# Attention heads of a decoder kernel paired across 32-row groups of TensorE

## The chip, the cores and the metric

The kernel runs on all eight cores of one Trainium2 chip. Each core takes two of the sixteen sequences and works alone; no data goes between cores. The time is the device time of the slowest core, in microseconds (us). Five engines matter: TensorE (PE for its matmuls, PEld for its weight loads), VectorE (DVE), ScalarE (ACT), GpSimd (POOL), and SyncE (SP), which only issues transfers here.

## The reference, cut to what matters

An input x of 16 x 256 x 128 passes a self-attention block, then a block with self-attention and cross-attention over 64 context tokens, then six layers of local attention and feed-forward. The change touches the first two blocks. They have 16 heads of 8 channels:

```
x = x + attn(layernorm(x))           # softmax(q k^T / sqrt(8), causal) v, then Wo
x = x + xattn(layernorm(x), ctx)     # softmax(q k^T / sqrt(8), causal) v
                                     #   + softmax(qc kc^T / sqrt(8)) vc, then Wp + bp
x = x + ffn_stack(layernorm(x))      # six layers, not touched by the change
```

All of it is float32. q, k and v of the second block have biases bq, bk, bv (and bcq, bck, bcv for the cross part).

## The kernel before, in words

`attention_blocks` does both attention blocks, `transformer_layers` the six layers, `add_and_store` the end. Each is a set of instruction streams, one for each engine, written out by hand in a fixed order with semaphores between them; no scheduler moves anything.

Channels lie on the partitions: q^T and k^T are 128 channels x 512 tokens (two sequences of 256). Head h has channels 8h to 8h+7, so each group of 32 partitions holds four heads. A head's scores are queries x keys. Before the change the multiplication always takes all 128 rows, and the wrong heads are kept out by zeros: `q_m[:, n]` is q^T with only heads n, n+4, n+8, n+12 left (`head_of` is the mask, L516), and `k_tiles[g]` is k^T with only the 32 rows of group g, the rest zeroed by GpSimd beforehand (L364). Head 4g+n is then `q_m[:, n]` times `k_tiles[g]`.

The work is cut in **units**: a self unit is two heads of one sequence (a block has 16 of them, 8 a sequence), a cross unit is four heads' worth of half a sequence (4 a sequence, in the second block only, placed after the 8 self units of their sequence). Units are numbered through each block: in the first 0 to 15; in the second self 0 to 7, cross 8 to 11, self 12 to 19, cross 20 to 23. The steps of a unit are:

- PE `scores(u)`: for each of the two heads a 128 x 128 product (L669), a 128 x 256 product (L670), and a bfloat16 product that adds the causal mask (L673). Every float32 product is issued as two matmul instructions. They write `bank[u % 2]`, one half for each head.
- DVE: four maxima (L578, L579 for the first head, L582, L583 for the second).
- ACT: four exponentials (L456), which follow the maxima.
- PE `turn(u)`: six transposes of the probabilities (L700), into one PSUM buffer.
- DVE for even units (L564) or ACT for odd units (L436): a copy of them to SBUF. In ACT's stream the copy of unit u-1 stands ahead of the exponentials of unit u.
- PE `mix(u)`: values times probabilities, 32 output rows a head (L727, L729; cross units L717).

PE's own order in the loop is `scores(u)`, `turn(u-1)`, `mix(u-2)`, and for a cross unit `shift(u)` (L683), which subtracts the maximum and waits for it. At the end of a sequence's units (a group) the outputs are copied, transposed (L739) and divided on DVE; the turn after that may have to wait for the division.

Before the units, `turn_tokens` (L624) transposes the normed input (`norm`, whose last step is L507), `project` multiplies it with the weights (L634 q, L635 k, L637 v, and for the second block L640 to L646), and `take_projections` on DVE (L514, L516, L525, L529) and ACT (L414, L417) lays out the operands. DVE's L598 and L599 prepare small bias tiles, and `project` of the first block waits for them. GpSimd's stream starts with memsets of padding tiles (L360 to L378), the longest of which is L377.

The order of the code around the change on PE's loop and on GpSimd's start is this:

```
for u in range(first, last):
    ... scores(u)
    if u > first: turn(u - 1)
    if u > first + 1: mix(u - 2)
    if is_cross(u): shift(u)
```

Of the kernel before, what the change touches and what calls it, by code (L numbers as in the profile page):

```python
# [115 lines left out]
def attention_weights(np, inp):  # L116

    w = np.zeros((P, A_COLS), np.float32)
    for n, name in enumerate(("Wq", "Wk", "Wv", "Wo")):
        w[:, n * P:(n + 1) * P] = np.asarray(inp["L0_attn_" + name]).T  # L120
    for n, name in ((4, "Wq"), (5, "Wk"), (6, "Wv"), (7, "Wp"), (A_CQ, "Wcq"), (A_CK, "Wck"), (A_CV, "Wcv")):
        m = np.asarray(inp["L0_xattn_" + name])
        w[:m.shape[0], n * P:(n + 1) * P] = m
    w[0, A_BP * P:(A_BP + 1) * P] = np.asarray(inp["L0_xattn_bp"])
    for n, name in ((B_Q, "bq"), (B_K, "bk"), (B_V, "bv"), (B_CQ, "bcq"), (B_CK, "bck"), (B_CV, "bcv")):
        w[:, A_BIAS + n] = np.asarray(inp["L0_xattn_" + name])
    return w
# [106 lines left out]
def attention_blocks(nc, c, x_in_dram, ctx_dram, w_attn, w_layers, x_out, t_layer):  # L234
# [19 lines left out]
    with ExitStack() as ctx:  # L254
# [3 lines left out]
        def sem(name):  # L258
            return ctx.enter_context(nc.semaphore("a_" + name))
# [25 lines left out]
        k_tiles = [a[:, 1].rearrange("p q a n -> p (q a n)")[:, n * NT:(n + 1) * NT]  # L285
                   for a in (t_layer.straight, t_layer.crossed) for n in range(2)]
# [25 lines left out]
        projected, operands, operands_a = sem("projected"), sem("operands"), sem("operands_a")  # L312
# [45 lines left out]
        def _(pool):  # L358
# [4 lines left out]
            for a in (t_layer.straight, t_layer.crossed):  # L363
                nc.gpsimd.memset(a[:, 1], 0.0)  # L364
# [25 lines left out]
        def _(act):  # L390
# [15 lines left out]
            def take_projections(blk):  # L406

                act.wait_ge(consts_set, 5)
                act.wait_ge(ones_set, 2)

                act.wait_ge(projected, 2 * blk + 1)
                for g in range(1, 4):
                    r = slice(32 * g, 32 * g + 32)
                    nc.scalar.activation(k_tiles[g][r], p_out[r, 1, :], ACT.Identity, bias=bias(B_K if blk else B_ZERO)[r])  # L414

                act.wait_ge(projected, 2 * blk + 2)
                last = nc.scalar.copy(v_a[:, :, :, 0:8],  # L417
                                      p_prob[:, 1, :].rearrange("p (t h d) -> p t h d", t=4, d=8))
                if blk:
                    for n in range(4):  # L420
                        last = nc.scalar.activation(qc_m[:, n, :], p_prob[:, 0, :], ACT.Identity,
                                                    bias=bias_cq[:, n:n + 1], scale=head_of[:, n:n + 1])
                last.then_inc(operands_a, 1)
# [64 lines left out]
        def _(dve):  # L488
# [22 lines left out]
            def take_projections(blk):  # L511

                dve.wait_ge(projected, 2 * blk + 1)
                nc.vector.tensor_scalar(k_tiles[0][0:32], p_out[0:32, 1, :], bias(B_K if blk else B_ZERO)[0:32], None, ALU.add)  # L514
                for n in range(4):
                    last = nc.vector.tensor_scalar(q_m[:, n, :], p_out[:, 0, :], bias(B_Q if blk else B_ZERO),  # L516
                                                   head_of[:, n:n + 1], ALU.add, ALU.mult)
                    if n == 1:

                        last.then_inc(operands, 1)  # L520
# [11 lines left out]
                last.then_inc(operands, 1)  # L532
# [85 lines left out]
        def _(pe):  # L618
# [32 lines left out]
            def scores(u):  # L651
# [13 lines left out]
                else:  # L665
                    for n in range(2):
                        h = 2 * d + n
                        q, k = q_m[:, h % 4, at_s:at_s + T], k_tiles[h // 4][:, at_s:at_s + T]
                        nc.tensor.matmul(s[:, n, 0:P], q[:, 0:P], k[:, 0:P], start=True, stop=True)  # L669
                        nc.tensor.matmul(s[:, n, P:384], q[:, P:T], k, start=False,  # L670
                                         stop=True, skip_group_check=True)

# [31 lines left out]
            def mix(u):  # L704
# [6 lines left out]
                if is_cross(u):  # L711
                    pt = prob_t[:, u % 2].rearrange("p a b -> p (a b)")
                    for g in range(4):
                        for n in range(2):
                            h = 2 * (d % 2) + n
                            col = (g % 2) * T + d // 2 * P
                            last = nc.tensor.matmul(p_out[32 * h:32 * h + 32, g // 2, col:col + P],  # L717
                                                    vc_a[:, seq, 4 * g + h, :],
                                                    pt[:, (2 * n + g // 2) * P:(2 * n + g // 2 + 1) * P],
                                                    start=False, stop=True, skip_group_check=True)  # L720
                else:
                    for n in range(2):
                        h = 2 * d + n
                        g, rows = h // 4, slice(32 * (h % 4), 32 * (h % 4) + 32)
                        col = (g % 2) * T

                        nc.tensor.matmul(p_out[rows, g // 2, col:col + T], v_a[:, 2 * seq, h, :],  # L727
                                         prob_t[:, u % 2, n, 0:T], start=g % 2 == 0, stop=True, skip_group_check=True)
                        last = nc.tensor.matmul(p_out[rows, g // 2, col + P:col + T], v_a[:, 2 * seq + 1, h, :],  # L729
# [13 lines left out]
            def units(first, last, blk):  # L743
                for u in range(first, last):
                    if u < first + 2:

                        pe.wait_ge(operands, 2 * blk + u - first + 1)
# [835 lines left out]
```

## Time and profile before

| what | us |
|---|---|
| median of three runs | 853.84 |
| their range | 853.25 to 913.87 |
| span of the profiled execution, slowest core (core 1) | 850.5 |
| spans of the eight cores | 842.8 to 850.5 |
| PE busy in that span | 791.6 |
| ACT, DVE, POOL busy | 494.7, 450.5, 328.8 |
| first block's units on PE (from the first scores) | 18.4 to 70.7 |
| second block's units on PE | 92.0 to 170.5 |

The profiled execution's own device time is not listed apart; its span of 850.5 lies 3.3 below the median of the runs. A row of the timeline gives start, duration, engine, line, what is written and read, and how many instructions it merges; `[...]` behind it is idle time before it and who ended it. A row of a table by stretches gives the busy time of PE and PEld in the stretch, in brackets how many instructions lie in it, and the granted clock (1.00 is 2.4 GHz, 0.50 is 1.2 GHz).

### The profile page before, as it was taken

The numbers are of one execution on the slowest core, as the hardware profiler recorded it, in microseconds if no ns is written. First come the engines' busy times: TensorE is split into PE (matmuls) and PEld (weight loads), VectorE is DVE, ScalarE is ACT, GpSimd is POOL, SyncE is SP. The second block draws the span as 40 slices with busy tenths as digits, with TensorE's granted clock in tenths as the row PEclk, the third lists the DMA queues.
The fourth block names the chain that finished last, engine by engine and source line by source line (L and its number), as shares of the span: only waits on it lengthen the run. The fifth ranks groups of instructions, "written<-read, shape, count | busy, mean of one in ns | idle before, by whom it ended". The sixth has DMA issues, their size and how long they took to land. (4 is left out here: it accounts for less than half of the span.)

```text
span 850.5 us, 13273 instructions; the slowest of 8 cores (842.8 to 850.5 us)
## 1 busy us (share of the span) xinstructions
PE 791.6 (93%) x4962; PEld 635.8 (75%) x4962; DVE 450.5 (53%) x888; ACT 494.7 (58%) x903; POOL 328.8 (39%) x316
## 2 busy tenths in 40 slices
PE   4998899968999999999999999999999999999986
PEld 2776577647969879698796987969879698796954
DVE  4563545356272664726647266472664726648322
ACT  3543744437276575765656657576575765657531
POOL 5202000007174641746417454174641746417100
PEclk9997999969599999999999999999999999999998
DMA  7000000021000300003000020000300000000000
GB/s 220 1 2 1 0 2 1 1 79 50 1 0 2 115 14 1 1 2 123 6 1 1 1 114 15 1 1 1 119 10 1 1 2 1 1 2 1 1 0 13
DMA packets 3424, 19.26 MB, mean 23 GB/s; under 512 B 672, under 2 KB 2336, under 8 KB 2592
## 3 DMA queue, kind: packets, MB, share of 16 engines
q1 hardware_dynamic: 3360, 18.41, 6.1%
q8 instruction: 40, 0.66, 0.3%
q14 instruction: 24, 0.20, 0.1%
HBM read 18.14 MB, written 0.26 MB: 22 GB/s over the span
## 5 line engine op out<-in xcount | busy, mean ns | idle before, releaser
L1376 PEld LDWEIGHTS f_pscore<-t_k_t,t_q_blocks 128*128 128x128 f32 x1536 | 192.1, 198 | 1.5
L1376 PE MATMUL f_pscore<-t_k_t,t_q_blocks 128*128 128x64 f32 x1536 | 187.5, 278 | 0.0
L947 POOL TENSOR_TENSOR f_prob<-f_prob,f_rden 128x512 f32<-128x512 f32 x48 | 52.1, 1086 | 270.3 <-DVE f_rden L1208 270.3
L1025 ACT COPY t_q_blocks<-f_q_t 32x512 f32<-32x512 f32 x192 | 118.2, 616 | 49.1 <-PE f_pscore L1376 47.1
L940 POOL TENSOR_TENSOR f_rot<-f_up,f_vp 128x512 f32<-128x512 f32 x96 | 133.4, 1394 | 27.5 <-DVE t_k_t L1186 26.1
L930 POOL TENSOR_TENSOR f_sqs<-f_sq 128x256 f32<-128x256 f32 x96 | 69.2, 734 | 136.0 <-ACT f_sq L1003 136.0
L1408 PE MATMUL f_pscore<-f_prob_t,t_xw 128*128 128x512 f32 (+2 forms) x240 | 96.2, 517 | 1.5 <-ACT f_prob_t L1057 0.7
L1173 DVE TENSOR_TENSOR f_up<-f_pqk,t_straight 128x512 f32<-128x512 f32 x96 | 65.7, 684 | 46.4 <-ACT f_sq L1003 28.8
L1197 DVE TENSOR_REDUCE f_negmax<-f_pscore 128x8 fp32r<-128x512 f32 x48 | 33.2, 692 | 104.2 <-PE f_pscore L1376 103.9
L1422 PE MATMUL f_plast<-f_y_t,t_w_vo 128*128 128x256 f32 x384 | 85.4, 380 | 0.8 <-issue 0.8
L1422 PEld LDWEIGHTS f_plast<-f_y_t,t_w_vo 128*128 128x128 f32 x384 | 72.0, 190 | 11.9 <-issue 2.6
L1333 PE MATMUL f_plast<-f_sqs,t_head_ones 128*128 128x256 f32 x192 | 64.2, 427 | 15.2 <-POOL f_sqs L930 14.3
L1003 ACT ACTIVATE f_sq<-f_pqk 128x512 f32<-128x512 f32 x96 | 54.6, 592 | 20.9 <-PE f_pqk L1321 20.7
L1319 PE MATMUL f_pqk<-f_xs_hi,t_wqk_hi 128*128 128x256 f32 x192 | 63.8, 332 | 1.7 <-issue 1.7
L1174 DVE TENSOR_TENSOR f_vp<-f_pqk,t_crossed 128x512 f32<-128x512 f32 x96 | 65.4, 681 | 0.0
L1333 PEld LDWEIGHTS f_plast<-f_sqs,t_head_ones 128*128 128x128 f32 x192 | 30.9, 192 | 44.7 <-POOL f_sqs L930 40.0
L1408 PEld LDWEIGHTS f_pscore<-f_prob_t,t_xw 128*128 128x128 f32 x240 | 38.5, 189 | 29.6 <-issue 10.8
L1320 PE MATMUL f_pqk<-f_xs_lo,t_wqk_hi 128*128 128x256 f32 x192 | 55.0, 287 | 0.0
L1321 PE MATMUL f_pqk<-f_xs_hi,t_wqk_lo 128*128 128x256 f32 x192 | 54.9, 286 | 0.0
L1057 ACT COPY f_prob_t<-f_pturn 128x512 f32<-128x512 f32 x48 | 28.1, 586 | 37.5 <-PE f_pturn L1399 37.5
L456 ACT ACTIVATE a_prob<-a_ps,a_negmax 128x128 f32<-128x128 f32 (+1 forms) x128 | 43.6, 424 | 10.1 <-DVE a_negmax L579 10.0
L1013 ACT ACTIVATE f_rn<-f_plast 128x512 f32<-128x512 f32 x48 | 28.7, 598 | 34.8 <-PE f_plast L1333 34.5
(191 smaller groups left out, 1409.7 us busy)
## 6 DMA issues: line engine op xcount, KB each, us to landing
t_raw<-w_layers SPq DMA_DIRECT2D x6, 2632.0 KB, 10.4
a_w<-w_attn SPq DMA_DIRECT2D x1, 772.0 KB, 6.7
t_trig<-consts SPq DMA_DIRECT2D x1, 512.0 KB, 7.7
a_x<-x SPq DMA_DIRECT2D x1, 256.0 KB, 3.2
out<-stream SPq DMA_DIRECT2D x1, 256.0 KB, 2.9
t_ident<-consts SPq DMA_DIRECT2D x1, 64.0 KB, 3.3
a_causal<-consts SPq DMA_DIRECT2D x1, 64.0 KB, 3.3
a_ctx_t<-ctx_t SPq DMA_DIRECT2D x2, 32.0 KB, 6.3
```

What stands on the lines that cost most here:

```text
L930: nc.gpsimd.tensor_tensor(out=sqs[:, m % 2], in0=sq[:, m % 2, 0], in1=sq[:, m % 2, 1], op=ALU.add)\
L940: nc.gpsimd.tensor_tensor(out=rot[:, k % 3], in0=up[:, m % 2], in1=vp[:, m % 2, ::-1, :], op=ALU.add).then_inc(rotated, 1)
L1025: last = nc.scalar.copy(q_blocks[r, k % 3, :, :, i, :], q_t[r, j % 2].rearrange("p a (w n) -> p a w n", n=WINDOW))
L1173: nc.vector.tensor_tensor(out=up[:, m % 2], in0=src, in1=straight[:, slot, t], op=ALU.mult)
L1174: nc.vector.tensor_tensor(out=vp[:, m % 2], in0=src, in1=crossed[:, slot, t], op=ALU.mult).then_inc(scaled, 1)
L1319: nc.tensor.matmul(out, hi, xs_hi[:, n % 2, :], start=True, stop=False)
L1320: nc.tensor.matmul(out, hi, xs_lo[:, n % 2, :], start=False, stop=False)
L1321: last = nc.tensor.matmul(out, lo, xs_hi[:, n % 2, :], start=False, stop=True)
L1333: nc.tensor.matmul(p_norm[:, t * T:(t + 1) * T], head_ones[:], sqs[:, m % 2, :], start=True, stop=True)\
L1376: last = nc.tensor.matmul(out[:, KEYS * w:KEYS * (w + 1)], q_blocks[:, k % 3, ab, w].rearrange("p i n -> p (i n)"), k_t[:, j, ab, WINDOW * ...
L1408: last = nc.tensor.matmul(p_score[:, w % 2, at_j * P:to_j * P].rearrange("p (j n) -> p j n", n=P), xw[:, w, :], prob_t[:, at_j:to_j, w // ...
L1422: last = nc.tensor.matmul(p_att, w_vo[:, layer_of(it) % 2, 8 * (head % 2) + head // 2, :], y_t[:, head, :], start=(head == 0), stop=(head ...
```

## The change

The two heads of a self unit now come from two neighbouring groups of 32 rows: the unit d of a sequence takes r = d // 2, and heads 4g + r for g = 2(d % 2) and 2(d % 2) + 1. Both operands of their products are cut to the 32 rows of the group, so the key tile needs no zeros: one tile `k_m` with all 128 rows serves all heads, made by one ACT instruction (before: one on DVE and three on ACT, of 32 rows each). The two memsets that zeroed the key tiles go away on GpSimd. Products of the two heads alternate: both 128-column ones, then both 256-column ones, then both masks. The output rows of head 4g + r are group g instead of group r, in self and cross units, and the output projections' weight rows and the value biases are permuted on the host to match; for cross units the eight products of a unit now go to four groups of 32 output rows in turn instead of two. DVE lays out queries for r = 0, 1 first, then (in the second block) the cross operands, then the queries for r = 2, 3; before, all queries came first. PE waits for them accordingly.

```diff
+    by_output = np.arange(P).reshape(4, 4, P // HEADS).transpose(1, 0, 2).reshape(P)
...
+    for n in (3, 7):
+        w[:, n * P:(n + 1) * P] = w[by_output, n * P:(n + 1) * P]
...
-        k_tiles = [a[:, 1].rearrange("p q a n -> p (q a n)")[:, n * NT:(n + 1) * NT]
-                   for a in (t_layer.straight, t_layer.crossed) for n in range(2)]
+        k_m = t_layer.straight[:, 1].rearrange("p q a n -> p (q a n)")[:, 0:NT]
...
-            for a in (t_layer.straight, t_layer.crossed):
-                nc.gpsimd.memset(a[:, 1], 0.0)
...
-                for g in range(1, 4):
-                    r = slice(32 * g, 32 * g + 32)
-                    nc.scalar.activation(k_tiles[g][r], p_out[r, 1, :], ACT.Identity, bias=bias(B_K if blk else B_ZERO)[r])
+                nc.scalar.activation(k_m[:], p_out[:, 1, :], ACT.Identity, bias=bias(B_K if blk else B_ZERO))\
+                    .then_inc(keys_set, 1)
...
-                nc.vector.tensor_scalar(k_tiles[0][0:32], p_out[0:32, 1, :], bias(B_K if blk else B_ZERO)[0:32], None, ALU.add)
-                for n in range(4):
...
+                lay_queries((0, 1))
                 if blk:
...
+                    last.then_inc(operands, 1)
+                lay_queries((2, 3))
...
                 else:
+
+                    r = d // 2
+                    rows = [slice(32 * g, 32 * g + 32) for g in (2 * (d % 2), 2 * (d % 2) + 1)]
                     for n in range(2):
-                        h = 2 * d + n
-                        q, k = q_m[:, h % 4, at_s:at_s + T], k_tiles[h // 4][:, at_s:at_s + T]
-                        nc.tensor.matmul(s[:, n, 0:P], q[:, 0:P], k[:, 0:P], start=True, stop=True)
-                        nc.tensor.matmul(s[:, n, P:384], q[:, P:T], k, start=False,
-                                         stop=True, skip_group_check=True)
-
+                        nc.tensor.matmul(s[:, n, 0:P], q_m[rows[n], r, at_s:at_s + P], k_m[rows[n], at_s:at_s + P],
+                                         start=True, stop=True)
+                    for n in range(2):
+                        nc.tensor.matmul(s[:, n, P:384], q_m[rows[n], r, at_s + P:at_s + T], k_m[rows[n], at_s:at_s + T],
+                                         start=False, stop=True, skip_group_check=True)
+                    for n in range(2):
                         last = nc.tensor.matmul(s[:, n, :].rearrange("p (a k) -> p a k", k=T)[:, :, 0:P], ident_b[:],
...
-                    for g in range(4):
-                        for n in range(2):
-                            h = 2 * (d % 2) + n
-                            col = (g % 2) * T + d // 2 * P
-                            last = nc.tensor.matmul(p_out[32 * h:32 * h + 32, g // 2, col:col + P],
+                    for n in range(2):
+                        for g in range(4):
+                            r = 2 * (d % 2) + n
+                            col = (r % 2) * T + d // 2 * P
+                            last = nc.tensor.matmul(p_out[32 * g:32 * g + 32, r // 2, col:col + P],
...
-                    if u < first + 2:
-
-                        pe.wait_ge(operands, 2 * blk + u - first + 1)
+                    if u == first:
+
+                        pe.wait_ge(keys_set, blk + 1)
+                        pe.wait_ge(operands, 2 * blk + 1)
+                    if blk and u == first + 1:
+
+                        pe.wait_ge(operands, 4)
+                    if u == first + 4:
+
+                        pe.wait_ge(operands, 5 if blk else 2)
```

Three places show the order. First GpSimd's stream at the start of the program, before:

```order
L362 MEMSET a_kc_tiles 128x512
L364 MEMSET t_straight 128x1024
L364 MEMSET t_crossed 128x1024
L365 MEMSET a_vc_a 128x1024
L367 MEMSET a_v_a 128x64
L369 MEMSET a_vc_a 64x4x4
L371 MEMSET a_vc_a 64x4x4
L375 MEMSET t_k_t 128x8x32
L377 MEMSET t_q_blocks 128x6144
L378 MEMSET t_xw 128x1024
```

and after, with the line numbers of the changed kernel:

```order
L366 MEMSET a_kc_tiles 128x512
L367 MEMSET a_vc_a 128x1024
L369 MEMSET a_v_a 128x64
L371 MEMSET a_vc_a 64x4x4
L373 MEMSET a_vc_a 64x4x4
L377 MEMSET t_k_t 128x8x32
L379 MEMSET t_q_blocks 128x6144
L380 MEMSET t_xw 128x1024
```

The two memsets of 1024 columns are gone, and all that stood behind them, the one of 6144 columns too, comes earlier by their time.

Second, one round of PE's loop in the first block (`a_ps` is PSUM, `t_w_vo` the memory in which the queries lie, `t_straight` the keys), before:

```order
L669 MATMUL a_ps<-t_straight,t_w_vo 128x128
L670 MATMUL a_ps<-t_straight,t_w_vo 128x256
L673 MATMUL a_ps<-a_causal,t_ident_b 128x2x128
L669 MATMUL a_ps<-t_straight,t_w_vo 128x128
L670 MATMUL a_ps<-t_straight,t_w_vo 128x256
L673 MATMUL a_ps<-a_causal,t_ident_b 128x2x128
L700 MATMUL a_ps<-t_ident,a_prob 128x128 x6
```

and after:

```order
L672 MATMUL a_ps<-t_straight,t_w_vo 128x128 x2
L675 MATMUL a_ps<-t_straight,t_w_vo 128x256 x2
L678 MATMUL a_ps<-a_causal,t_ident_b 128x2x128 x2
L705 MATMUL a_ps<-t_ident,a_prob 128x128 x6
```

The two heads' products now stand side by side, and both masks behind them; transposes and mix follow as they did.

Third, DVE at the start of the second block, from the norm to the first maxima, before:

```order
L507 TENSOR_SCALAR a_xn<-a_x_mid,a_moments,a_rstd 128x128 x4
L514 TENSOR_SCALAR t_straight<-a_ps,a_w 32x512
L516 TENSOR_SCALAR t_w_vo<-a_ps,a_w,a_head_of 128x512 x4
L525 TENSOR_SCALAR a_kc_tiles<-a_ps,a_w 32x128 x4
L529 COPY a_vc_a<-a_ps 64x4x4x8 x2
L578 TENSOR_REDUCE a_negmax<-a_ps 128x1
```

and after:

```order
L508 TENSOR_SCALAR a_xn<-a_x_mid,a_moments,a_rstd 128x128 x4
L517 TENSOR_SCALAR t_w_vo<-a_ps,a_w,a_head_of 128x512 x2
L526 TENSOR_SCALAR a_kc_tiles<-a_ps,a_w 32x128 x4
L530 COPY a_vc_a<-a_ps 64x4x4x8 x2
L517 TENSOR_SCALAR t_w_vo<-a_ps,a_w,a_head_of 128x512 x2
L580 TENSOR_REDUCE a_negmax<-a_ps 128x1
```

The key tile has left DVE, and two of the four query tiles moved behind the cross operands, ahead of the first maxima.

## Rows read from the trace of the kernel before

**Rows 1.** Timeline of core 1, 43 to 47 us: one round of PE's loop.
```profile
43.03 0.82 PE L700 MATMUL a_ps<-t_ident,a_prob 128*128 128x128 f32 x6
...
43.78 0.63 PE L727 MATMUL a_ps<-a_prob_t,a_v_a 128*32 128x256 f32 x4
43.88 0.80 ACT L436 COPY a_prob_t<-a_ps 128x768 f32<-128x768 f32 x1 [2.43 <-PE a_ps L700]
...
44.23 0.40 PE L729 MATMUL a_ps<-a_prob_t,a_v_a 128*32 128x128 f32 x4
...
44.56 0.49 PE L669 MATMUL a_ps<-t_straight,t_w_vo 128*128 128x128 f32 x2
44.58 1.36 ACT L456 ACTIVATE a_prob<-a_ps,a_negmax 128x128 f32<-128x128 f32 x4
...
45.42 0.39 PE L669 MATMUL a_ps<-t_straight,t_w_vo 128*128 128x128 f32 x2
...
46.19 0.82 PE L700 MATMUL a_ps<-t_ident,a_prob 128*128 128x128 f32 x6
```

**Rows 2.** By stretches, L206 alone: 64-row products; the row group changes near 80.15 us.
```profile
78.40:79.40 1.00, 1.00 (x7) 1.00 (x6) 0.50 0.00 0
...
80.10:81.10 1.00, 1.00 (x10) 1.00 (x9) 0.50 0.00 0
```

**Rows 3.** By stretches, L1376 alone: weights of 128 columns, products of 64.
```profile
225.00:230.00 5.00, 4.67 (x24) 4.82 (x23) 0.50 0.00 0
```

**Rows 4.** Timeline, PE from 64-row products to 128-row ones.
```profile
91.42 0.61 PE L646 MATMUL a_ps<-a_w,a_ctx_t 64*128 64x128 f32 x4
91.96 0.49 PE L669 MATMUL a_ps<-t_straight,t_w_vo 128*128 128x128 f32 x2
```

**Rows 5.** Timeline of core 1, the start of the program.
```profile
3.08 0.95 POOL L364 MEMSET t_straight<- 128x1024 f32 x1
...
5.88 1.19 DVE L507 TENSOR_SCALAR a_xn<-a_x,a_moments,a_rstd 128x128 f32<-128x128 f32 x4
...
6.93 5.29 POOL L377 MEMSET t_q_blocks<- 128x6144 f32 x1
...
9.42 2.83 DVE L598 TENSOR_SCALAR a_bias_cq<-a_head_of,a_w 128x4 f32<-128x4 f32 x1 [2.35 <-issue]
...
9.44 1.12 PE L624 MATMUL a_ps<-t_ident,a_xn 128*128 128x128 f32 x4 [9.44 <-DMA a_w<-w_attn]
...
10.59 0.58 ACT L400 COPY a_h_t<-a_ps 128x512 f32<-128x512 f32 x1 [0.48 <-PE a_ps L624]
...
12.33 2.08 PE L634 MATMUL a_ps<-a_h_t,a_w 128*128 128x512 f32 x2 [1.78 <-DVE a_bias_v L599]
...
15.90 1.86 PE L637 MATMUL a_ps<-a_w,a_h_t 128*128 128x128 f32 x8
...
18.38 0.49 PE L669 MATMUL a_ps<-t_straight,t_w_vo 128*128 128x128 f32 x2 [0.61 <-DVE t_w_vo L516]
```

**Rows 6.** Timeline of core 0, DVE and then POOL in the same place.
```profile
8.56 4.43 DVE L598 TENSOR_SCALAR a_bias_cq<-a_head_of,a_w 128x4 f32<-128x4 f32 x1 [2.08 <-issue]
...
12.01 0.96 POOL L378 MEMSET t_xw<- 128x1024 f32 x1
```

**Rows 7.** Timeline of core 1, DVE at the start of the second block.
```profile
90.12 2.94 DVE L516 TENSOR_SCALAR t_w_vo<-a_ps,a_w,a_head_of 128x512 f32<-128x512 f32 x4
92.99 1.42 DVE L525 TENSOR_SCALAR a_kc_tiles<-a_ps,a_w 32x128 f32<-32x128 f32 x4
...
95.05 0.29 DVE L578 TENSOR_REDUCE a_negmax<-a_ps 128x1 fp32r<-128x128 f32 x1
```

**Rows 8.** Timeline of core 1, a cross unit: maximum, mix, shift.
```profile
127.43 0.69 DVE L572 TENSOR_REDUCE a_negmax<-a_ps 128x8 fp32r<-128x512 f32 x1 [2.12 <-PE a_ps L661]
127.79 1.07 PE L717 MATMUL a_ps<-a_prob_t,a_vc_a 128*32 128x128 f32 x16
...
128.79 0.48 PE L683 MATMUL a_ps<-a_negmax,t_ident_r 128*128 128x512 f32 x1
```

More of the change, by code:

```diff
@@ L123, in attention_weights @@
         w[:m.shape[0], n * P:(n + 1) * P] = m
+    for n in (3, 7):
+        w[:, n * P:(n + 1) * P] = w[by_output, n * P:(n + 1) * P]
     w[0, A_BP * P:(A_BP + 1) * P] = np.asarray(inp["L0_xattn_bp"])
     for n, name in ((B_Q, "bq"), (B_K, "bk"), (B_V, "bv"), (B_CQ, "bcq"), (B_CK, "bck"), (B_CV, "bcv")):
-        w[:, A_BIAS + n] = np.asarray(inp["L0_xattn_" + name])
+        b = np.asarray(inp["L0_xattn_" + name])
+        w[:, A_BIAS + n] = b[by_output] if n in (B_V, B_CV) else b
     return w
@@ L311, in attention_blocks @@
             "moment", "rooted", "root_inv", "normed", "h_sum", "h_set"))
-        projected, operands, operands_a = sem("projected"), sem("operands"), sem("operands_a")
+        projected, keys_set, operands, operands_a = (sem(n) for n in ("projected", "keys_set", "operands", "operands_a"))
         scored_first, maxed_first = sem("scored_first"), sem("maxed_first")
@@ L513, in take_projections, with lay_queries @@
                 dve.wait_ge(projected, 2 * blk + 1)
-                nc.vector.tensor_scalar(k_tiles[0][0:32], p_out[0:32, 1, :], bias(B_K if blk else B_ZERO)[0:32], None, ALU.add)
-                for n in range(4):
[L516 to L520, printed above, removed]
+                def lay_queries(heads):
+                    for n in heads:
+                        last = nc.vector.tensor_scalar(q_m[:, n, :], p_out[:, 0, :], bias(B_Q if blk else B_ZERO),
+                                                       head_of[:, n:n + 1], ALU.add, ALU.mult)
+                    last.then_inc(operands, 1)
+                lay_queries((0, 1))
                 if blk:
@@ L531, in take_projections @@
                             bank[1][r, 0, P:P + T].rearrange("p (s b h d) -> p s b h d", s=4, b=2, d=8)[:, :, n])
-                last.then_inc(operands, 1)
+                    last.then_inc(operands, 1)
+                lay_queries((2, 3))
             def copy_outputs(k):
@@ L712, in mix @@
                     pt = prob_t[:, u % 2].rearrange("p a b -> p (a b)")
-                    for g in range(4):
-                        for n in range(2):
-                            h = 2 * (d % 2) + n
-                            col = (g % 2) * T + d // 2 * P
-                            last = nc.tensor.matmul(p_out[32 * h:32 * h + 32, g // 2, col:col + P],
-                                                    vc_a[:, seq, 4 * g + h, :],
+                    for n in range(2):
[3 more added lines that the diff above has]
+                            last = nc.tensor.matmul(p_out[32 * g:32 * g + 32, r // 2, col:col + P],
+                                                    vc_a[:, seq, 4 * g + r, :],
                                                     pt[:, (2 * n + g // 2) * P:(2 * n + g // 2 + 1) * P],
@@ L721, in mix @@
                 else:
+                    r = d // 2
+                    col = (r % 2) * T
                     for n in range(2):
[L723 to L729, printed above, removed]
+                        g = 2 * (d % 2) + n
+                        rows = slice(32 * g, 32 * g + 32)
+                        nc.tensor.matmul(p_out[rows, r // 2, col:col + T], v_a[:, 2 * seq, 4 * g + r, :],
+                                         prob_t[:, u % 2, n, 0:T], start=r % 2 == 0, stop=True, skip_group_check=True)
+                        last = nc.tensor.matmul(p_out[rows, r // 2, col + P:col + T], v_a[:, 2 * seq + 1, 4 * g + r, :],
                                                 prob_t[:, u % 2, n, T:384], start=False, stop=True,
```

## The prediction, as it was put on record

> **What bounds the kernel.** I read the page first: PE is busy for 791.6 of 850.5 us, far ahead of the others. The change touches only the two attention blocks, some 170 us, so what counts is the limit there, and I read that in the timeline of one round of PE's loop [rows 1]. The reader is to see that PE never pauses: transposes at 43.03, mix from 43.78, scores from 44.56, the next transposes at 46.19. The round takes 3.16 us: 0.75 transposes, 0.78 mix, 1.63 scores. ACT idles 2.43 us before its copy, waiting for PE. So work taken off PE shortens the round, until another chain holds it.
>
> **What the products cost.** Let a be the time of one float32 matmul instruction of 128 columns. Transposes are 6a. A head's scores are two instructions of 128 columns and two of 256, so 6a, and a mask of 256 bfloat16 columns; from the second head's start (45.42) to the next transposes (46.19) is 0.77. The whole scores are 14a, if a mask is one a, plus 0.10 us that the first head has over the second (0.49 against 0.39 for the same pair [rows 1]): 1.63 = 14a + 0.10, a = 0.109. Transposes take 0.75 = 6a + 0.09, and I read the 0.09 as the pause where PE goes from full products to 32-column ones. A change of the array's division thus costs 0.09 pause and 0.10 for a weight load that nothing hides, 0.19 together. Products of 64 rows followed by full ones show the same 0.49 [rows 4].
>
> The Trainium skill (TensorEngine Tiling (Array Packing), Key Properties) says that changing the tiling mode drains TensorE; by that rule the change adds a drain to each unit, and the trace agrees, at 0.19.
>
> **Do two heads run at once?** For column groups the trace says yes: the mix of two heads is 12a of instructions and takes 0.78, no more than 6a plus the switches [rows 1]. For row groups there is one place: L206 multiplies 64 rows, first the upper half of the array, then the lower. In a microsecond inside one half 7 of its matmuls lie, in the one around the change of half 10, at the same clock of 0.50 [rows 2]. The two halves overlap, and weight loads with them (9 against 6). That matters, since a load alone lasts as long as 128 columns of products: L1376, with products of only 64 columns, still needs 4.67 / 24 = 0.195 us each at that clock [rows 3].
>
> **1. Scores of self units.** After: both heads side by side 6a = 0.65, entering load 0.10, pause before the masks 0.09, masks 2a = 0.22, and between 0 and 0.10 for the mask's weights: 1.07 to 1.17, I take 1.12, in the middle. That saves 0.51 of 1.63. Where a full product stands ahead of the scores (nothing to transpose with 32 columns in between), entering is new too: 0.51 - 0.19 = 0.32.
>
> The Trainium skill (TensorE: Matmul & The Clock Gate, Packing small matmuls) has four row tiles at 3.07 times one, not 4. By that, an estimate, side by side would take 0.65 x 4 / 3.07 = 0.85 and the saving would be 0.31. No run here shows that figure; the overlap of rows 2 is what I go by.
>
> **2. What holds the round then.** In ACT's order the copy of an odd unit precedes the exponentials of the next even one. From the odd unit's transposes (43.03) to the copy 0.85, to the exponentials (44.58) 0.70, these 1.36, and about 0.06 of signal before PE can transpose: 2.97 us [rows 1]. A PE round would be 3.16 - 0.51 = 2.65. So a step from an odd to an even unit saves only 0.19; one from even to odd, whose copy is DVE's, saves 0.51. DVE's maxima of both heads now come together, some 0.1 us later than the first head's do, and the copy ahead of the exponentials covers that.
>
> Counting the turns by the program's order: full 0.51 in 6 steps of the first block and 5 of the second, 5.61; 0.19 in 6 and 5, 2.09; 0.32 in 4 (the first step of each block, the one behind the first block's output transposes, the one from cross to self), 1.28. One step behind the second block's cross units has a shorter scores and a shorter mix; its bounds are 0.19 and 0.88, I take 0.6, near the upper, as that ACT copy has four transposes and not six. The steps with cross scores, and the one that waits for the division of a group, get nothing. Sum 9.6.
>
> **3. Mix of cross units.** 16 instructions in two column groups take from 127.79 to 128.79 [rows 8], about 8a and a switch. In four groups: at best 4a less, 0.44; with three at a time 16/3 a, 0.29 less; I take 0.37. The shift behind it needs the maximum, done at 127.43 + 0.69 = 128.12, and the mix would end at 128.4, so this is real. Five such mixes lie on the path (1.85); the last two of the block give 0.57, since the second waits for ACT's copy. Sum 2.4.
>
> **4. Start of the units.** In the first block PE ends projecting at 15.90 + 1.86 = 17.76 and starts scores at 18.38, waiting for DVE's second query tile [rows 5]. Without the key tile ahead of it on DVE that wait of 0.6 goes; the first maximum comes 0.1 later: -0.5. In the second block two query tiles go behind the cross operands. DVE then waits for the last projection, 91.42 + 0.61 = 92.03 [rows 4], does the cross operands (92.99 to 95.05, 2.06) and two tiles of 0.72 (2.87 from 90.12 to 92.99 for four): 95.6 for the first maximum against 95.05 [rows 7]: +0.55.
>
> **5. GpSimd's memsets.** This is the part that speaks against the change. DVE's L598, four elements a partition, lasts 2.83 us, from 9.42 to 12.25, and GpSimd's big memset L377 ends at 12.22 [rows 5]. On core 0 it lasts 4.43, to 12.99, and there the memset behind it ends at 12.97 [rows 6]. Something of DVE's waits for GpSimd's memsets to finish. The two removed ones took 0.95 each, overlapped, about 1.8 together. So L377 starts at 5.1 instead of 6.93 and ends at 10.4; and L507, the last step of the norm, starts at 5.88, now inside it. L507 is the same operation, SBUF to SBUF. If it waits as L598 does, it starts at 10.4, and the next memset (0.96) can slip in among its four instructions, which take 1.1: done at 11.5 to 12.5. Transposes and the copy (9.44 to 11.17) follow, then PE: 13.3 to 14.3 against 12.33, so +1.0 to +2.0. I take +2.0, as core 0 shows GpSimd's next memset going first. If L507 does not wait, L598 ends at 10.4 and PE starts when the copy is done, 11.2: -1.1.
>
> The Trainium skill (SBUF — State Buffer, Who interferes with whom) says that a two-port `tensor_scalar` on VectorE and any GpSimd instruction exclude each other for a whole instruction; the trace agrees with the two ends above.
>
> **Removed at no cost:** three of ACT's key instructions. ACT's next one waits for the projection of v, at 17.8, and the value copy and table load behind it move with part 4.
>
> **Sum:** -9.6 - 2.4 - 0.5 + 0.55 + 2.0 = -10.0. The profiled span of 850.5 becomes 840.5; the median of the runs stands 3.3 above that span, and 853.84 becomes **843.8**.
>
> **Rivals.**
> A. Row groups do not overlap at 32 rows, or the loads of 128 columns take turns. Each unit's scores then keep 14a and gain a switch, 0.19: over 30 units +5.7, and with part 5's +2.0, parts 3 and 4 at -2.4 it ends at 859: slower. It decides from the point where the two heads' products take over 1.15 us together instead of 0.65. Against it: rows 2. For it: rows 2 show 64-row groups, a half clock and one occasion. Chance 0.09.
> B. Half an overlap, or another chain (DVE's four maxima in a row, then its copy) holds the even-to-odd steps as ACT holds the others. Those 11 steps then save 0.19: 3.5 less, 847.3; with a cold clock at the delayed start (L637's eight matmuls take 0.23 each, twice the a of rows 1) another 1 or 2, to 849. Chance 0.2.
> C. L507 is not held up: 3.1 better, 840.7. Against it: rows 5 and 6. Chance 0.1.
> D. The scores shrink, but ACT's steps save as much as the rest, as its copy moves ahead: 11 x 0.32 = 3.5 better, 840.3, with C 837. Chance 0.06.
>
> **Numbers.** Forecast 843.8, chance 0.55. Range 838.5 to 850: it holds the forecast with its bounds (scores 1.07 to 1.17 are 1 us; part 5 1 us; part 3 0.5 us; the slowest core's own spread, 842.8 to 850.5 among cores with equal work), B, C and most of D, and leaves out A and mishaps. Over 2% (17 us) is about what a measurement of this kernel can tell from no change. Faster by that needs 836.8, beyond D: 0.04. Slower needs 870.9, far beyond A: 0.02. Within: 0.94.
>
> **What would show it.** In the profile after: the first row of a round, from transposes to transposes, alternates near 2.65 and 2.97; L672's and L675's matmuls start in pairs; scores fill 1.12; L722's sixteen take about 0.6; L508 begins before 6 us and ends near 12; L636 starts near 14.3. I am wrong in part 1 if L672 and L675 start one after another, in part 2 if both kinds of step are equal, in part 5 if L508 ends near 7.

## The result, and the profile after

The changed kernel takes **843.71 us** (median of 4 runs, 838.82 to 845.78) against 853.55 for the kernel before beside it: a ratio of **0.9887, interval 0.9851 to 0.9923**. Faster by 1.1 %, within the 2 % called the same; the forecast was 843.8. The profiled execution took 844.23 us, its slowest core 842.0. Some executions of either kernel run with the cores of one die at a lower clock and take longer (913.87 for the kernel before), and every ratio here leaves them out.

One round of PE's loop, in the timeline of core 1 after (start, us, engine, line; in brackets the idle time before it and who ended it), against [rows 1]:

```profile
41.46 0.82 PE L705 MATMUL a_ps<-t_ident,a_prob 128*128 128x128 f32 x6
...
42.99 0.49 PE L672 MATMUL a_ps<-t_straight,t_w_vo 32*128 32x128 f32 x4
43.01 1.36 ACT L457 ACTIVATE a_prob<-a_ps,a_negmax 128x128 f32<-128x128 f32 x4
...
43.32 0.60 PE L675 MATMUL a_ps<-t_straight,t_w_vo 32*128 32x256 f32 x4
43.85 0.39 PE L678 MATMUL a_ps<-a_causal,t_ident_b 128*128 128x256 bf16 x2
44.43 0.87 PE L705 MATMUL a_ps<-t_ident,a_prob 128*128 128x128 f32 x6 [0.19 <-ACT a_prob L457]
...
46.87 0.39 PE L678 MATMUL a_ps<-a_causal,t_ident_b 128*128 128x256 bf16 x2
...
47.10 0.82 PE L705 MATMUL a_ps<-t_ident,a_prob 128*128 128x128 f32 x6
```

The four matmul instructions of 128 columns now take 0.49 us, which [rows 1] need for two, the load that nothing hides included. The masks take 0.23 until the next transposes can follow (46.87 to 47.10), so the whole scores go from 42.99 to 43.85 + 0.23 = 44.08: **1.09** instead of 1.63. The turns last 44.43 - 41.46 = **2.97** and 47.10 - 44.43 = **2.67**. At the end of the first stands the new wait: PE idle for 0.19, ended by ACT's exponentials.

The start of the program, timeline of core 4, against [rows 5] (the second and third row give L508's first instruction alone, then all four together):

```profile
4.96 5.23 POOL L379 MEMSET t_q_blocks<- 128x6144 f32 x1
...
6.08 5.07 DVE L508 TENSOR_SCALAR a_xn<-a_x,a_moments,a_rstd 128x128 f32<-128x128 f32 x1
...
6.08 5.64 DVE L508 TENSOR_SCALAR a_xn<-a_x,a_moments,a_rstd 128x128 f32<-128x128 f32 x4
...
10.11 0.96 POOL L380 MEMSET t_xw<- 128x1024 f32 x1
...
11.87 1.09 PE L626 MATMUL a_ps<-t_ident,a_xn 128*128 128x128 f32 x4 [11.87 <-DVE a_xn L508]
12.99 0.59 ACT L402 COPY a_h_t<-a_ps 128x512 f32<-128x512 f32 x1 [2.93 <-PE a_ps L626]
13.72 1.19 PE L636 MATMUL a_ps<-a_h_t,a_w 128*128 128x512 f32 x1 [0.77 <-ACT a_h_t L402]
```

The last step of the norm, 1.19 us long before, lasts 5.64. Its first instruction ends at 6.08 + 5.07 = 11.15, just behind the end of GpSimd's second memset (10.11 + 0.96 = 11.07) and not behind that of the large one (10.19); the other three are done by 11.72. It is so on all eight cores. All eight cores start projecting at 13.7; before, at 12.2 to 13.2.

A cross unit, timeline of core 5, PE alone, against [rows 8]:

```profile
119.50 0.65 PE L722 MATMUL a_ps<-a_prob_t,a_vc_a 128*32 128x128 f32 x16
120.08 0.48 PE L688 MATMUL a_ps<-a_negmax,t_ident_r 128*128 128x512 f32 x1
```

From the mix to the shift 0.58 us instead of 1.00.

What the prediction did not have stands at the start of the second block. First DVE, ACT and PE in the timeline of core 1 (the scores of unit 1 at 90.17, the first transposes at 95.03), then the same core by stretches (busy us and, in brackets, instructions of PE, PEld, DVE, ACT and POOL; then the granted clock, where 1.00 is 2.4 GHz and 0.50 is 1.2):

```profile
88.07 1.44 DVE L526 TENSOR_SCALAR a_kc_tiles<-a_ps,a_w 32x128 f32<-32x128 f32 x4 [1.52 <-PE a_ps L648]
...
90.15 1.53 DVE L517 TENSOR_SCALAR t_w_vo<-a_ps,a_w,a_head_of 128x512 f32<-128x512 f32 x2
90.17 0.49 PE L672 MATMUL a_ps<-t_straight,t_w_vo 32*128 32x128 f32 x4 [0.95 <-DVE a_vc_a L530]
...
91.59 0.28 DVE L580 TENSOR_REDUCE a_negmax<-a_ps 128x1 fp32r<-128x128 f32 x1
...
92.28 1.28 ACT L457 ACT_TABLE_LOAD   x1 [0.94 <-DVE a_negmax L581]
...
95.03 1.51 PE L705 MATMUL a_ps<-t_ident,a_prob 128*128 128x128 f32 x6 [3.62 <-issue]
```

```profile
88.00:91.00 3.00, 2.05 (x19) 1.12 (x18) 2.82 (x8) 2.93 (x5) 0.00 (x0) 1.00 0.00 0
91.00:94.00 3.00, 0.42 (x4) 0.11 (x2) 2.79 (x9) 2.05 (x4) 0.00 (x0) 0.77 0.00 0
94.00:97.00 3.00, 1.97 (x10) 1.67 (x12) 0.42 (x1) 2.18 (x7) 0.00 (x0) 0.50 0.00 0
97.00:100.00 3.00, 3.00 (x18) 1.96 (x16) 1.69 (x5) 0.02 (x1) 0.00 (x0) 0.50 0.00 0
...
103.00:106.00 3.00, 3.00 (x16) 1.89 (x15) 2.11 (x5) 1.36 (x4) 0.00 (x0) 0.50 0.00 0
```

The kernel before, the same core at the same place (its units start some 4 us later), PE's two pauses and then the stretches:

```profile
95.08 0.49 PE L669 MATMUL a_ps<-t_straight,t_w_vo 128*128 128x128 f32 x2 [1.32 <-DVE a_vc_a L529]
...
98.50 0.85 PE L700 MATMUL a_ps<-t_ident,a_prob 128*128 128x128 f32 x6 [1.63 <-issue]
```

```profile
91.00:94.00 3.00, 2.75 (x17) 1.98 (x16) 2.97 (x6) 2.52 (x4) 0.00 (x0) 1.00 0.00 0
94.00:97.00 3.00, 1.80 (x10) 1.24 (x10) 2.84 (x11) 2.69 (x4) 0.00 (x0) 1.00 0.00 0
97.00:100.00 3.00, 1.50 (x12) 1.39 (x13) 1.15 (x3) 2.63 (x9) 0.00 (x0) 1.00 0.00 0
```

PE has the scores of two units done by 91.4 and then nothing until 95.0; the clock falls to 0.50 at 92.6 and stays there until 106.3, with PE busy without a break from 95.0. On all eight cores such a stretch of 10 to 14 us lies in this place; in the kernel before no core has one there. (Another stretch, which ends with the projections at 85 to 92 us, is on most cores of both kernels.)

By stages, means of the eight cores in us (start: to the first projection; block: from a block's first projection to the start of its last transposes, of the normalised outputs; layers: from there to the end of the program). The last row is the slowest core of each.

| | start | block 1 | between | block 2 | layers | span |
|---|---|---|---|---|---|---|
| before | 12.6 | 61.7 | 10.2 | 89.0 | 673.4 | 846.8 |
| after | 13.7 | 57.3 | 9.8 | 86.1 | 670.4 | 837.3 |
| before, core 1 | 12.3 | 61.7 | 11.6 | 89.1 | 675.7 | 850.5 |
| after, core 4 | 13.7 | 56.0 | 11.6 | 85.4 | 675.3 | 842.0 |

The mean hides two kinds of core twice. Block 1 takes 56.0 to 56.7 on five cores and 58.7 to 59.0 on three, which have 6.8 us at half clock near 22 to 29 us. And the layers, whose code is untouched, take 667.2 to 667.6 or 675.2 to 676.0; the longer ones have a half-clock stretch near 204 to 225 us. Core 3 and core 4 after, by stretches:

```profile
210.00:220.00 10.00, 9.87 (x68) 8.06 (x68) 6.56 (x13) 6.80 (x13) 6.73 (x8) 1.00 0.01 2
```

```profile
210.00:220.00 10.00, 10.00 (x47) 9.72 (x47) 1.49 (x3) 1.78 (x3) 1.04 (x1) 0.50 0.00 0
```

In the same ten microseconds 68 matmuls on one and 47 on the other. Before, seven cores had that stretch; after, three.

### The profile page after: what moved, and what is told of

Its sections match the earlier page's. It is cut to its first block and busy times, and to the rows that moved or that the text cites. A ratio compares the mean times of both kernels' runs of the same rounds, so it can differ in the third digit from the quotient of the medians.

```text
span 842.0 us, 13268 instructions; the slowest of 8 cores (830.3 to 842.0 us)
## 1 busy us (share of the span) xinstructions
PE 777.3 (92%) x4962; PEld 614.2 (73%) x4962; DVE 447.7 (53%) x886; ACT 492.0 (58%) x899; POOL 326.8 (39%) x314
## 5 line engine op out<-in xcount | busy, mean ns | idle before, releaser
L1435 PE MATMUL f_plast<-f_y_t,t_w_vo 128*128 128x256 f32 x384 | 85.4, 380 | 0.8 <-issue 0.8
L1346 PE MATMUL f_plast<-f_sqs,t_head_ones 128*128 128x256 f32 x192 | 64.3, 427 | 15.1 <-POOL f_sqs L943 14.3
```

The lines of the kernel that those rows point to most:

```text
L1346: nc.tensor.matmul(p_norm[:, t * T:(t + 1) * T], head_ones[:], sqs[:, m % 2, :], start=True, stop=True)\
L1435: last = nc.tensor.matmul(p_att, w_vo[:, layer_of(it) % 2, 8 * (head % 2) + head // 2, :], y_t[:, head, :], start=(head == 0), stop=(head ...
```

## The experiments

All start from the changed kernel. The theory at the outset: rows overlap, ACT's chain holds every second step, GpSimd's memsets hold DVE; and block 2's half clock comes from the pause of 3.62 us. Rivals: the rows do not overlap (A), the two heads' order matters, the half clock comes from the 32-row products themselves.

### Both heads on the same 32 rows

Both heads' products read the first head's rows; the scores of the second head are so left out of what is computed.

```diff
-rows = [slice(32 * g, 32 * g + 32) for g in (2 * (d % 2), 2 * (d % 2) + 1)]
+rows = [slice(32 * g, 32 * g + 32) for g in (2 * (d % 2), 2 * (d % 2))]
```

> The changed kernel, with both heads' products of a self unit taken from the first head's 32 rows (so the second head is not computed and the result is not the reference's; instruction counts, columns and switches are unchanged). If the gain of the change comes from two row groups working at once, the four products of a unit now queue in one group: scores take 0.10 + 12 x 0.109 + 0.09 + 0.22 = 1.7 us instead of 1.09, a step of the loop is 3.2 to 3.3 us, and the first block's units take some 10 us more than in the changed kernel. If the gain came from 32-row products being cheap by themselves, scores stay at 1.09 us and nothing moves.

Measured: 875.17 us (one run), beside 852.07. Its timeline on core 1, at full clock:

```profile
26.80 0.71 PE L672 MATMUL a_ps<-t_straight,t_w_vo 32*128 32x128 f32 x4
27.35 1.02 PE L675 MATMUL a_ps<-t_straight,t_w_vo 32*128 32x256 f32 x4
28.31 0.39 PE L678 MATMUL a_ps<-a_causal,t_ident_b 128*128 128x256 bf16 x2
28.54 0.82 PE L705 MATMUL a_ps<-t_ident,a_prob 128*128 128x128 f32 x6
```

Scores of 1.74 instead of 1.09: the overlap hangs on different rows, and 0.65, the whole second head, is what it gives. The round is 3.26, PE never waits, and every step is equal: the alternation is gone with the shorter scores. A first block at full clock then takes 63.4 (core 1) against 61.7 before: without overlap the change would lose, by 0.10 a unit where rival A had 0.19. But most of the 23 us above the kernel before is clock: cores 1 and 5, with the least of it at half, end at 850.0, core 6 at 873.4. Core 2 by stretches, then core 4:

```profile
20.00:25.00 5.00, 5.00 (x19) 3.32 (x18) 2.14 (x8) 1.57 (x5) 2.96 (x5) 0.56 0.02 8
25.00:30.00 5.00, 5.00 (x20) 3.77 (x19) 2.37 (x8) 1.36 (x4) 2.49 (x4) 0.50 0.00 0
30.00:35.00 5.00, 5.00 (x21) 2.91 (x20) 0.31 (x1) 2.06 (x5) 0.00 (x0) 0.50 0.00 0
```

```profile
14.00:18.00 4.00, 4.00 (x8) 1.94 (x8) 0.48 (x1) 0.39 (x1) 0.00 (x0) 1.00 1.00 327
18.00:22.00 4.00, 4.00 (x23) 3.06 (x22) 3.47 (x8) 2.49 (x5) 0.00 (x0) 1.00 0.26 100
22.00:26.00 4.00, 3.86 (x16) 2.79 (x15) 2.28 (x6) 2.38 (x8) 3.72 (x6) 0.58 0.00 0
```

PE is busy for all of each stretch on core 2, and has half the clock. On core 4 it was busy for all of 14 to 22 us, and the clock fell at 22.7. So a pause is not the only way into it.

### All 128 rows again, at the changed kernel's order

Each product reads all rows, so what is computed are the scores of the whole tile and not of one head.

```diff
-rows = [slice(32 * g, 32 * g + 32) for g in (2 * (d % 2), 2 * (d % 2) + 1)]
+rows = [slice(0, P)] * 2
```

> The changed kernel, with every product of a self unit's scores over all 128 rows (so heads are mixed and the result is not the reference's; order, tiles and everything else as changed). Two questions. Time: scores go back to 1.5 to 1.6 us and the loop to 3.1 to 3.2 us, if rows in different groups are what shortened them. Clock: all eight cores of the changed kernel, and all eight with the queries first, run at half clock from about 92 us on. If the clock follows from TensorE's pause before the second block's first transposes, the half clock stays here, as that pause is unchanged; if it follows from how little of the array the 32-row products use, it is gone here, as in the kernel before.

Measured: 852.78 (one run), beside 853.44. Core 1, PE's timeline at the start of block 2, and by stretches:

```profile
97.37 0.38 PE L678 MATMUL a_ps<-a_causal,t_ident_b 128*128 128x256 bf16 x2
...
100.82 0.85 PE L705 MATMUL a_ps<-t_ident,a_prob 128*128 128x128 f32 x6 [3.07 <-issue]
```

```profile
98.00:101.00 3.00, 0.18 (x2) 0.21 (x3) 1.57 (x6) 2.92 (x7) 0.00 (x0) 1.00 0.00 0
101.00:104.00 3.00, 3.00 (x15) 2.45 (x14) 0.96 (x1) 0.97 (x3) 0.00 (x0) 0.60 0.00 0
```

The pause is nearly as long, 3.07 against 3.62, and the half clock behind it is 3.4 us long (six cores; two have none) instead of 10 to 14. Behind a pause of this length the long one came only with the 32-row products. By stages: block 1 61.9 and block 2 88.5, within 0.5 of before: nearly the whole gain of the blocks goes with the narrower products. (In block 2 the four-group mix of 2.4 should have shown. It is set against the later first maximum and the short half clock; these were not told apart.)

### The second half of the queries ahead of the wait

```diff
 lay_queries((0, 1))
+lay_queries((2, 3))
 ...
-lay_queries((2, 3))
 ...
-pe.wait_ge(operands, 4)
+pe.wait_ge(operands, 5)
```

> The changed kernel, with VectorE laying out all four query tiles before it waits for the cross operands in the second block. My theory of the half-clock stretch that all eight cores now show from about 92 to 106 us: it follows the pause of TensorE of 3.6 us between the scores of unit 1 and the first transposes, which comes from the two query tiles ahead of the first maxima. Then the first maxima come 1.5 us earlier, the pause is about 2.1 us, the half clock is gone on most cores, and the second block's units take 82 to 84 us instead of 85 to 88: 3 to 5 us less in all. Rival: the clock falls because self units now keep TensorE less busy; then the half-clock stretch stays and only the 1.5 us are gained.

Measured: 851.65 (11 runs), ratio 0.9957, interval 0.9928 to 0.9985: slower than the changed kernel (0.9887, up to 0.9923), though the two intervals nearly touch, and not faster. Core 1, PE's timeline and stretches:

```profile
92.92 1.51 PE L705 MATMUL a_ps<-t_ident,a_prob 128*128 128x128 f32 x6 [2.45 <-issue]
```

```profile
91.00:94.00 3.00, 1.08 (x5) 1.12 (x6) 0.61 (x3) 2.99 (x9) 0.00 (x0) 0.50 0.00 0
94.00:97.00 3.00, 3.00 (x17) 1.96 (x16) 1.51 (x4) 0.07 (x1) 0.00 (x0) 0.50 0.00 0
```

The pause shrinks by 1.2 and block 2 to 85.2, but all cores keep the half clock, for 6.8 us on three and 13.7 on five, behind pauses of 2.43 to 2.71. The theory that this much shortening would do falls. The rest lies in the untouched layers: 674.8, with six cores of the longer kind. Two of these are of a third kind, 681.5 and 681.7, with half a clock for 37.6 us on end; one of them (core 7, 194.8 to 232.4) is the slowest core, 849.7. Nine runs fall into two groups, five of 844.8 to 847.6 and four of 851.7 to 852.3, and each of the four has one core of about 850 with a mean clock of 0.948. So the 7 us between the groups go with such a core, and not with the order on DVE, which is the same in both.

### The pause filled with idle products

Products of 128x512 whose result nobody reads, one ahead of the scores of block 2's second unit and three behind them.

```diff
+def fill(times):
+    for _ in range(times):
+        nc.tensor.matmul(p_out[:, 1, :], weight(A_SELF), h_t[:], start=True, stop=True)
 ...
 if blk and u == first + 1:
+    fill(1)
     pe.wait_ge(operands, 4)
 scores(u)
+if blk and u == first + 1:
+    fill(3)
```

> The changed kernel plus four idle products (128 x 512, float32, all rows, result unused, 0.85 us each at full clock): one before the scores of unit 1 of the second block, three behind them, in TensorE's pause of 0.95 and 3.6 us. If the half clock of 91 to 106 us follows from that pause, it is gone on most cores and the second block's units take about 82.5 us instead of 85 to 88. If it follows from the 32-row products in the loop, it comes all the same, and nothing is gained.

Core 1, PE's timeline and stretches:

```profile
90.11 2.74 PE L751 MATMUL a_ps<-a_h_t,a_w 128*128 128x512 f32 x6
93.89 0.84 PE L705 MATMUL a_ps<-t_ident,a_prob 128*128 128x128 f32 x6 [1.03 <-issue]
```

```profile
91.00:94.00 3.00, 1.97 (x6) 0.69 (x5) 1.65 (x7) 2.85 (x7) 0.00 (x0) 1.00 0.00 0
94.00:97.00 3.00, 3.00 (x26) 2.02 (x27) 2.05 (x5) 1.28 (x5) 0.00 (x0) 1.00 0.00 0
```

The half clock is gone on all eight cores and block 2 takes **82.1** (80.8 to 82.7) instead of 86.1. That is the direct measure of what it cost in this block: 4.0 us. The program takes 846.58 all the same (5 runs, ratio 0.9910, 0.9879 to 0.9941): seven cores now have the longer kind of layers, two of them (the slowest, 844.2 and 844.5) the third kind, 681.5 and 681.6; the mean is 675.4 against 670.4.

### The memsets

Once the large memset waits for the constants, the last of which is ACT's conversion at L468; once the two removed memsets are put back.

```diff
+pool.wait_ge(consts_set, 5)
 nc.gpsimd.memset(t_layer.q_blocks[:], 0.0)
```

> The changed kernel, with GpSimd's memset of 6144 columns waiting until VectorE and ScalarE have set the constants. If the norm's last step (L508) stood behind that memset, it now takes 1.1 us, TensorE's first transposes start at 9.4, the projection at 11.2 instead of 13.7, and the first block ends 2.5 us earlier. If L508 was late for another reason (its input, ScalarE's root), its end stays at 11.7 and nothing is gained. In the whole time the 2.5 us may be hidden by where half-clock stretches fall.

```diff
+for a in (t_layer.straight, t_layer.crossed):
+    nc.gpsimd.memset(a[:, 1], 0.0)
```

> The changed kernel with the two memsets of 1024 columns put back at their old place on GpSimd (now useless). By the theory that timing of the big memset alone decides: L508 takes 1.1 us again, the small bias step behind it waits to 12.2, and the projection starts at 12.3 (13.1 on cores where the next memset goes first) instead of 13.7; the first block ends 0.6 to 1.4 us earlier than in the changed kernel. Rival (memsets do not matter): 13.7 stays.

The first, core 1:

```profile
6.08 1.11 DVE L509 TENSOR_SCALAR a_xn<-a_x,a_moments,a_rstd 128x128 f32<-128x128 f32 x4
...
11.07 5.22 POOL L380 MEMSET t_q_blocks<- 128x6144 f32 x1 [6.05 <-ACT a_causal L468]
...
12.22 2.05 PE L637 MATMUL a_ps<-a_h_t,a_w 128*128 128x512 f32 x2 [0.77 <-ACT a_h_t L403]
```

The norm's step is back at 1.11 and PE starts at 11.0 to 12.2 (mean 11.5) instead of 13.7. With the memsets put back the step takes 1.18 on core 1, the large memset starts at 6.8 to 7.0, and PE starts at 12.1 to 14.2, mean 12.9, near the 12.6 before the change. Its latest are cores 2 and 6, where the last of the norm's four instructions began as the memset did and ended at 12.2, behind it. So removing the two memsets cost 0.8 to 1.1 us, and the wait gives back 2.2. In the whole program neither shows against the changed kernel: 843.52 (ratio 0.9893, 0.9843 to 0.9943) and 845.19 (one run).

### The heads one after the other in the program

```diff
 for n in range(2):
     nc.tensor.matmul(s[:, n, 0:P], q_m[rows[n], r, at_s:at_s + P], k_m[rows[n], at_s:at_s + P],
                      start=True, stop=True)
-for n in range(2):
     nc.tensor.matmul(s[:, n, P:384], q_m[rows[n], r, at_s + P:at_s + T], k_m[rows[n], at_s:at_s + T],
```

So all products of one head stand ahead of the other's.

> The changed kernel, with the four products of a self unit in the old order: both of the first head, then both of the second, then the masks. In the traces so far matmuls of other groups of rows or columns start ahead of earlier ones in the program (the two heads' mix starts within 14 ns though one head's four instructions stand before the other's). If that holds for rows, scores stay at 1.09 us and the order was not needed. If TensorE starts matmuls in program order, the overlap shrinks to one instruction pair: scores take about 0.10 + 9a + 0.3, 1.4 us, and a step 2.9 to 3.0.

Measured: 843.37 (one run). The scores take the same (43.00 to the masks at 43.86, against 42.99 to 43.85), pairs start 13 ns apart instead of 7, and the blocks are those of the changed kernel (57.3 and 86.0). The two heads' products start together though another stands between them in the program; here the order needs no care.

### Three together

The wait of the large memset, the queries first, and the pause filled with one idle product ahead and two behind.

> The changed kernel with the big memset waiting, the queries first in the second block, and the pause filled with three idle products (one before, two behind unit 1's scores). By parts, without half clocks: first block ends 2.5 us earlier, second 1.5 us shorter and 3 us more if the half clock at its start goes: 837 to 840 in the whole. What the layers' own half clock of 8 us does on each core I can't tell; on all cores it would be 845.

Measured: **836.49 us** (5 runs, 835.29 to 838.44), **ratio 0.9805, interval 0.9786 to 0.9823**, which beats both kernels: 7.2 below the changed one, whose interval ends at 0.9851. Its stages: start 11.8, block 1 57.7, between 8.7, block 2 81.2, layers 673.5, span 832.9. Against the changed kernel that is -1.9, +0.4, -1.1, -4.9 and +3.1. Seven cores have a longer kind of layers; core 4, without it, ends at 827.7. The three edits were not taken apart here; the stages say which did what.

## Why the prediction held, and where it did not

The sum was -10.0 on the slowest core's span; it came to 842.0 - 850.5 = -8.5, and the median of the runs stands 1.7 above that span and not 3.3, which carried the forecast of 843.8 to within 0.1. That closeness is luck: 1.5 too much gain and 1.6 too much offset cancelled. The terms show more of it. Core 1 before and core 4 after have the same longer layers, so their difference can be read stage by stage: start +1.4 (forecast +2.0), block 1 -5.7 (-5.3, from 4.2 for its twelve steps, 0.64 for two steps behind full products, 0.5 for the start), block 2 -3.7 (-6.6), the rest -0.4 (0).

**1. Scores of self units: right.** 1.09 in a bound of 1.07 to 1.17. That rows overlap was read from [rows 2], at half clock and in another stage; same rows and different rows (1.74 and 1.09) now show it directly. The Trainium skill (TensorE: Matmul & The Clock Gate, Packing small matmuls) gives four row tiles a speedup of 3.07; taken over to two groups that is, as an estimate, scores of 1.3. The trace does not agree: two groups cost here what one does, 1.09 in all. Rival A falls.

**2. What holds the round: right.** 2.97 as forecast and 2.67 for 2.65. The new wait has ACT's exponentials as its releaser, as the sum along ACT's order had it. Rival B falls: even-to-odd steps are not held, and the colder start that it priced did not come: from L636 to L639 core 1 takes 17.26 - 13.71 = 3.55 us, before 15.90 - 12.33 = 3.57. Rival D falls with the same rows.

**3. Mix of cross units: right for one unit.** 0.42, between the 0.37 taken and the bound of 0.44. That it comes to 2.4 over the block was not measured apart.

**4. Start of the units: right in its sum, wrong in what else it does.** In the first block the scores on core 1 start 19.18 - 13.71 = 5.47 after the projection, where they had 18.38 - 12.33 = 6.05: the 0.6 of the forecast. PE's own wait there did not go, though (0.74 for 0.61); its eight products at L639 take 1.18 instead of 1.86. In the second block, from the end of the last projection to the first maximum, core 1 has 91.59 - 88.04 = 3.55 where it had 95.05 - 92.03 = 3.02: +0.53 for a forecast +0.55. The step stopped there. It did not ask what PE does meanwhile. PE has two units' scores, and then nothing until maxima, a table load of 1.28 and the first exponentials have gone by. The second unit's scores now start 0.9 earlier after the last projection, since the operands that they wait for stand ahead of two query tiles on DVE, and are 0.55 shorter; the first transposes come 0.5 later. So pauses of 1.32 and 1.63 became 0.95 and 3.62. Behind the long one the granted clock halves for 10 to 14 us, and by the run with the pause filled block 2 loses 4.0 us to it. Core 0 of that run, which has the same stage between the blocks as core 4 after (11.5 and 11.6), takes 82.7 for block 2, and 82.7 - 89.1 = -6.4 against a forecast of -6.6: the terms of the block hold, and the missing one is the clock. **This is the step that failed**: the price of a longer pause was put at its length alone, in a kernel whose own trace has half-clock stretches in other places ([rows 2], [rows 3]).

**5. The memsets: right in mechanism, high in size.** L508 begins at 5.5 to 6.2 on the eight cores and ends at 11.7, forecast "before 6 us" and "near 12". The next memset did go first, as forecast: on every core L508's first instruction ended just behind it, at 11.14 to 11.15. PE starts at 13.7 and not 14.3 because the large memset ended at 10.2 and not 10.4, and because the four instructions needed 0.65 behind the memsets and not 1.1. That is 0.6 of the term. Rival C falls. By the Trainium skill (SBUF — State Buffer, Who interferes with whom) a two-port `tensor_scalar` on VectorE and a GpSimd instruction exclude each other for a whole instruction; the trace agrees, with 1.1 us of work in L508 that ended only behind memsets of 5.23 and 0.96.

**Not in the forecast at all:** three cores with 6.8 us of half clock in block 1 (+2.6 there), which the slowest core did not have; and the layers' kinds of core. Seven cores before and three after had the longer kind. Over ten profiles of kernels with the same layers in the order of this text, the number was 7, 3, 6, 3, 6, 7, 4, 5, 2, 7: some 8 us for each core, 14 for the third kind, larger than most terms of the sum. The program's time is that of the slowest of eight, so it nearly always contains one such core.

It looks like a draw, but the ten traces order their 80 cores. Take for each core the moment at which the half clock near the end of block 2 begins, against the start of that block's last transposes. On 30 cores it began 1.05 to 1.38 us ahead of them or 0.91 to 1.30 behind, and all 30 have layers of 666.1 to 667.6. On 49 it began between 0.99 ahead and 0.82 behind, and all 49 have layers of 672.9 to 681.9. The last (core 7 of the run with three edits) had it 5.05 behind, and 680.5. So between two kernels a shift of some tenths there can go with 6 to 14 us. No run set it on purpose, and whether it is the cause, and what places the fall of the clock, stays open. Nor is it shown that the 4.0 us of the filled pause come free: the three kernels with no half clock at the start of block 2 (the one before, the filled pause, the three edits) have seven cores of the longer kinds each, the six with the long one two to six, and the one with 3.4 us of it three.

## What to carry to other kernels

Two small contractions that sit in different row groups of the array and write different banks ran side by side for the price of one, plus a pause of about 0.1 us to go back to full products. When PE is made faster, follow the next chain (here ACT's copy and exponentials) to know which steps gain, and look where PE now waits longest: with products of few rows around that place, a few idle full products made their block 4.0 us shorter, though alone they did not make the program shorter (846.58 against 843.71). Compare stages core by core before a gain of 1 % is believed: one stage that no edit touches took 666 to 682 us. Before an "unneeded" GpSimd instruction is removed, see what the one behind it will then run against.

## What was not expected of the hardware

- A half clock with PE busy without a break: 20.6 to 37.7 us on core 2 of the kernel with both heads on the same rows, PE 5.00 of 5.00 us in every stretch, and from 22.7 on core 4, with PE busy for all of 14 to 22. With all 128 rows in the same order no core had it in the first block (one run each). The two kernels differ only in the rows that their products read.
- Pauses of 2.43 to 2.71 us among 32-row products were followed by 6.8 to 13.7 us of half clock on all eight cores, one of 3.07 among 128-row ones by 3.4 us of it on six of eight, and one of 1.03 behind full products by none.
- Pairs of products in different row groups start 7 ns apart, and their weight loads overlap too: L672's four of 32 rows in 0.30 us, as long as L642's two of 128 rows.
- DVE's first L508 had waited behind a memset from 5.5 to 6.2 us on, and the next memset, which began only at 10.11, still went ahead of it, on all eight cores. Before the change L598 ended behind the next memset on three cores (0, 2 and 4; [rows 6] are core 0) and ahead of it on five. What decides this was not settled.
